# A language-model tower on one core: the graph attention of the next pass worked up to its divided values in the waits of the third and last layer, and its output projection summed with the table rows on TensorE

## The chip, the cores and the metric

The program runs on one core of a Trainium2 chip. The metric is the device time of the whole program in microseconds (us). Three executions of the kernel before took 1152.86, 1157.85 and 1159.99 us; one more execution was profiled, and all rows below come from it.

## What is computed

Eight sequences of 256 tokens go through a tower of nine blocks with 64 features; `h = h + block(layernorm(h))` after each. The part around the change is the first attention, a graph attention over 256 token rows whose allowed pairs come from an edge list. Its input depends only on the token (a vocabulary of 64), since it follows the token block directly:

```python
h = _L0_tok_ref(x, ...)                       # a table of 64 rows, looked up by token
h = h + _L0_attn_ref(_layernorm(h), edges, Wq, bq, Wk, bk, Wv, bv, Wo, bo, gamma, beta)
# _L0_attn_ref: 8 heads of 8; softmax over the allowed pairs, values, projection by Wo and bo,
# the block's own input added, layer norm with gamma and beta
h = h + _L0_ffn_ref(_layernorm(h), ...)       # lattice experts, 6 of 64
...                                           # L1 and L2: attention and experts each
h = h + _L3_attn_ref(_layernorm(h), ...)      # full attention, one head of 64
h = h + _L3_ffn_ref(_layernorm(h), ...)       # rms norm, causal attention of 4 heads, 8 experts
```

## The kernel before

The sequences are worked in four passes (`PASSES`) of two sequences each; the two are the chains `c` = 0 and 1 (`CH`), and each has two tiles of 128 rows (`TILES`). Every engine has its own program, written out by hand in the order in which it runs, and waits on named semaphores; there is no scheduler. TensorE's memory `ps` is cut into four banks per chain, `bank(c, j)`, which all blocks use in turn. All layers of one pass run one after another; a few pieces of the next pass already lie inside this one.

Of the graph attention, the scores of the next pass (`graph_counts`, `graph_scores`, `graph_max`, `graph_shift`, `graph_exp`) are made inside the L1 and L2 layers of this pass and rest in `sm`. What remains, and is done at the start of the next pass:

- `graph_rows` (TensorE): for each chain the edge counts by token (`hot`, `allow`), and the token rows by a one-hot product with two tables, `tabs[:, 0]` (the hidden rows) and `tabs[:, 1]` (the normed rows), in one product of 128 columns.
- L1760 (VectorE): `sm` times the edge counts; L1766 and L1767 copy the token rows to `h` and `xn`.
- Sixteen transposes of `sm` (TensorE), L1224 (ScalarE) copies them to `pT`, sixteen small products with `vblk` (the values), L1227 copies, four transposes back, L1773 and L1777 (VectorE) divide by the sums and write `att`.
- `features("L0_attn_out")`: four transposes, L1152 copies them to `xT`; `project` multiplies by `L0_Wo`.
- `post_norm`: L1567 adds `xn`, L1521 to L1528 are the statistics, L409 (GpSimd) the inverse root, L1571, L1573 and L1578 finish `h`.

`hold(j, n)` is n products of `ident` with `ident` into a bank that nobody reads; they stand in waits of TensorE, and go by the name `ps<-pack_early 128*128 128x128` in the profile. `mm` is L447, `turn` (a transpose) is L451. A product of type f32 shows as two records. `sequences_out` turns the last rows of the pass that ends; the closing sum of a pass is L2068.

Where the change puts the work, there are two long waits. In the L2 experts VectorE has made `gate` (L1958) and waits for the first products to mask (L1964). After the full attention of L3 (`attention(STEP["L3"], ...)`), VectorE and GpSimd work two norms in a row (L1726 to L1998) while TensorE runs 25 holds:

```python
                features("L3_qkv_in", xc, busy=25)
                project(TURN["L3_qkv_in"], xT, wide("L3_wqkv"))
```

Of the kernel before, what the change touches and what calls it, by code (L numbers as in the profile page):

```python
# [39 lines left out]
    "L0_attn_out", "L0_ffn_in", "L1_attn_in", "L1_ffn_in", "L2_attn_in", "L2_ffn_in",  # L40
# [3 lines left out]
    "L0_attn_post", "L0_ffn_pre", "L0_ffn_post", "L1_attn_pre", "L1_k", "L1_ffn_pre",  # L44
# [9 lines left out]
    "rstd_ready": 24, "l1_roped": 4, "l1_scales": 8, "a0_counts": 2, "a0_rows": 2, "a0_scores": 2,  # L54
    "a0_probsT_ps": 2, "a0_avT_ps": 2, "a0_avT": 2, "a0_av": 2, "rows_turned": 18, "projection_ready": 18, "lattice_turned": 2 * 2 * LT,
# [6 lines left out]
    "logits_exp": 6, "lattice_zT": 2 * 2 * LT, "lattice_out": 2, "l1_sq": 6, "l1_k_roped": 2, "l1_k_sq": 2, "l1_var_ps": 4, "qk_ready": 6, "l1_qT": 4, "at_probs": 24,  # L62
    "at_probsT": 24, "l3_c_used": 2, "f2_maskT": 2, "f2_relu": 2, "f4_silu": 16, "f4_hT_first": 6, "f4_hT_second": 6, "f4_yT_ps": 1, "f4_yT": 1, "f4_rows": 1,
    "hotT_ready": 2, "hot_ready": 2, "a0_pen": 2, "a0_max": 2, "a0_probs": 2, "rows_ready": 18,
    "variance_ready": 24, "logits_shifted": 6, "lattice_z": 2 * 2 * LT, "l1_q_used": 4, "qk_rows": 6, "l1_var": 6,
# [4 lines left out]
def build(nc, dram, out, cols):  # L70
    with ExitStack() as ctx:
# [161 lines left out]
        gmax = sb2("gmax", [P, 16])  # L233
        qa = pT
# [15 lines left out]
        def banks2(c, j):  # L250
# [33 lines left out]
        a0_counts, a0_rows, a0_pen, a0_scores, a0_max, a0_exp, a0_probs, a0_probsT_ps, a0_probsT, a0_avT_ps, a0_avT, a0_av = [  # L284
            sem("a0_" + n) for n in ("counts", "rows", "pen", "scores", "max", "exp", "probs", "probsT_ps", "probsT", "avT_ps", "avT", "av")]
# [101 lines left out]
        def _(pool):  # L387
# [17 lines left out]
            for i in range(PASSES):  # L405
# [18 lines left out]
                for n in ("L0_attn_post", "L0_ffn_pre", "L0_ffn_post", "L1_attn_pre", "L1_k", "L1_ffn_pre",  # L424
# [17 lines left out]
        def _(pe):  # L442
# [319 lines left out]
            def graph_rows(c):  # L762

                for t in TILES:
                    for j in TILES:
                        mm(bank(c, 3)[:, T + t * D:T + (t + 1) * D], allow[:, j, t * P:(t + 1) * P], hot[c][:, j, :],
                           start=(j == 0), stop=(j == 1))
                for t in TILES:
                    last = mm(bank(c, 3)[:, t * P:(t + 1) * P], hotT[c][0:D, t * P:(t + 1) * P],
                              tabs[:].rearrange("p a b -> p (a b)"))  # L770
                last.then_inc(a0_rows, 1)

            for i in range(PASSES):
# [9 lines left out]
                if i == 0:  # L783
                    mm(bank(1, 2)[0:D, 0:2 * D], fold_T[:, 1, :], w("L2_Wkv"))
                    mm(bank(1, 2)[0:D, 6 * D:7 * D], fold_T[:, 0, :], w("L2_Wq")).then_inc(fold_ps, 1)
                hold(2 if i == 0 else 6, 16 if i == 0 else 3)
                if i == 0:
                    pe.wait_ge(folded, 1)
                for c in CH:
                    pe.wait_ge(a0_probs, due(a0_probs, c + 1))  # L790
                    for t in TILES:
                        for hp in range(4):
                            last = turn(bank(c, t)[:, hp * P:(hp + 1) * P],
                                        sm[c][:, t, 2 * hp:2 * hp + 2, :].rearrange("p a b -> p (a b)"))
                    last.then_inc(a0_probsT_ps, 1)
                for c in CH:
                    pe.wait_ge(a0_probsT, due(a0_probsT, c + 1))
                    for t in TILES:
                        for hp in range(4):
                            r = slice(32 * hp, 32 * hp + 32)  # L800
                            last = mm(bank(c, 2)[r, t * P:(t + 1) * P], vblk_all[:, hp, :],
                                      pT[c][:, t * 512 + hp * P:t * 512 + (hp + 1) * P])
                    last.then_inc(a0_avT_ps, 1)
                    hold(0, 1 + c)
                for c in CH:
                    pe.wait_ge(a0_avT, due(a0_avT, c + 1))
                    for t in TILES:
                        last = turn(bank(c, 2)[:, T + t * P:T + (t + 1) * P], xT2[c][:, t * P:(t + 1) * P])
# [202 lines left out]
                hold(3, 4)  # L1011
# [25 lines left out]
                n = TURN["L3_attn_in"]  # L1037

# [85 lines left out]
        def _(act):  # L1124
# [89 lines left out]
            for i in range(PASSES):  # L1214
# [3 lines left out]

                if i == 0:
                    for c in CH:  # L1220
                        graph_exp(c, 0)
                for c in CH:
                    act.wait_ge(a0_probsT_ps, due(a0_probsT_ps, c + 1))
                    a(pT[c][:], banks2(c, 0).rearrange("p a b -> p (a b)"), ACT.Copy).then_inc(a0_probsT, 1)  # L1224
                for c in CH:
                    act.wait_ge(a0_avT_ps, due(a0_avT_ps, c + 1))
                    a(xT2[c][:], bank(c, 2)[:, 0:T], ACT.Copy).then_inc(a0_avT, 1)  # L1227
                features("L0_attn_out")
# [97 lines left out]
                attention(STEP["L3"], 1, 1, True, lambda s, c, e, t: 0.125, between=lambda: operands(1))  # L1326
                features("L3_qkv_in")
# [25 lines left out]
        def _(dve):  # L1353
# [160 lines left out]
            for i in range(PASSES):  # L1514
# [242 lines left out]
                for c in CH:  # L1757
                    dve.wait_ge(a0_exp, due(a0_exp, c + 1))
                    dve.wait_ge(a0_rows, due(a0_rows, c + 1))
                    v.tensor_tensor(sm[c][:], sm[c][:], bcast_mid(tv(bank(c, 3)[:, T:T + P]), 8),  # L1760
                                    ALU.mult).then_inc(a0_probs, 1)
                if i > 0:
                    dve.wait_ge(closed, due(closed, 0))
                for c in CH:
                    g = bank(c, 3)[:, 0:2 * P].rearrange("p (t a d) -> p t a d", t=2, a=2)
                    last[c] = done(v.tensor_copy(h[c][:], g[:, :, 0, :]))  # L1766
                    last[c] = done(v.tensor_copy(xn[c][:], g[:, :, 1, :]))  # L1767
                for c in CH:
                    dve.wait_ge(a0_av, due(a0_av, c + 1))
                    o = bank(c, 2)[:, T:2 * T].rearrange("p (x f) -> p x f", f=32)[:, :, 0:18].rearrange(  # L1770
                        "p x (g d) -> p x g d", g=2)
                    r = rr[c][:].rearrange("p (x g) -> p x g", g=2)
# [409 lines left out]
```

## Time and profile before

| | |
|---|---|
| three executions | 1152.86, 1157.85, 1159.99 us |
| the profiled execution | 1151.06 us, its span 1149.3 us |
| TensorE busy | 1059.2 us (92%), the holds among it |
| VectorE busy | 770.1 us (67%) |
| ScalarE busy | 519.6 us (45%) |
| GpSimd busy | 152.0 us (13%) |
| mean granted TensorE clock | 0.990 of 2.4 GHz |

The busy share of TensorE says little here, because the holds count as work. What a stage costs is read from the chain of waits and from the order in time. The outputs of the four passes start out at 341.78, 611.86, 880.38 and 1146.92 us, so a pass takes some 268 us, and there are three places at which one pass ends and the next begins.

### The profile page before, as it was taken

What the parts mean: (1) busy time and instruction counts of PE and PEld (TensorE: products, weight loads), DVE (VectorE), ACT (ScalarE), POOL (GpSimd) and SP (SyncE); (2) the same over time, 40 slices, a digit from 0 to 9 for tenths busy, and PEclk for the clock granted to TensorE, in tenths of its full rate; (3) what the DMA queues carried; (4) which work ended last, traced back from release to release, by engine and by line L of the source; (5) the groups of instructions that cost most, each with busy time, mean ns of one, the idle gap of its engine ahead of it and who ended that gap; (6) DMA issues with size and microseconds to landing.
All of it is one profiled execution on the core that took longest, in us unless ns stands there. A gap on an engine that the chain in (4) does not pass through costs nothing.

```text
span 1149.3 us, 20746 instructions
## 1 busy us (share of the span) xinstructions
PE 1059.2 (92%) x7951; PEld 757.5 (66%) x7951; DVE 770.1 (67%) x2902; ACT 519.6 (45%) x1394; POOL 152.0 (13%) x152
## 2 busy tenths in 40 slices
PE   5899899899899999899989989999989989989987
PEld 4767565677658666666657766666756866567764
DVE  7867688555577678665565778665565778844556
ACT  6714289222444259431452439631253428922244
POOL 1000340000001170000001044000100125000010
PEclk9999999999999999999999999999999999999999
DMA  8005000000001300000000500000000400000000
GB/s 228 2 1 116 1 1 2 1 1 1 1 6 40 76 1 2 1 1 1 1 1 6 116 1 1 1 1 1 1 1 6 106 11 1 1 1 1 1 1 5
DMA packets 6718, 21.46 MB, mean 19 GB/s; under 512 B 3474, under 2 KB 4307, under 8 KB 4828
## 3 DMA queue, kind: packets, MB, share of 16 engines
q1 hardware_dynamic: 6620, 20.15, 7.6%
q8 instruction: 62, 1.02, 0.4%
q14 instruction: 36, 0.29, 0.1%
HBM read 19.10 MB, written 1.05 MB: 18 GB/s over the span
## 4 chain that ended last, share of the span: by engine, by line
PE 63%; DVE 23%; ACT 6%; POOL 5%; issue 2%; DMA 1%; SPq 0%; POOLq 0%; DVEq 0%
PE ps L447 47%; PE ps L451 16%; POOL rstd L409 5%; DVE att L2054 2%; DVE parts L1521 2%; ACT pr L1198 2%; DVE qT L2054 1%; ACT pT L1133 1%; DVE xc L1968 1%; DVE mv L1525 1%; DVE xn L1560 1%; DVE att L1839 1%; DMA vecs<-in_vecs 1%; ACT prT L1188 1%; DVE mx L1700 1%
## 5 line engine op out<-in xcount | busy, mean ns | idle before, releaser
L447 PE MATMUL ps<-pack_early 128*128 128x128 f32 x1766 | 229.3, 280 | 0.2
L447 PEld LDWEIGHTS ps<-pack_early 128*128 128x128 f32 x1766 | 211.0, 193 | 11.9 <-issue 10.2
L409 POOL TENSOR_TENSOR rstd<-st,half 128x2 f32<-128x2 f32 x96 | 68.6, 728 | 903.2 <-DVE st L1528 780.8
L1172 ACT ACTIVATE pr<-ps,nb,exs 128x128 f32<-128x128 f32 (+1 forms) x256 | 126.9, 513 | 1.0 <-DVE nb L1628 1.0
L451 PE MATMUL ps<-pack_early,pr 128*128 128x128 f32 x536 | 79.2, 282 | 15.2 <-DVE pr L1638 7.4
L451 PEld LDWEIGHTS ps<-pack_early,pr 128*128 128x128 f32 x536 | 57.2, 141 | 42.5 <-DVE pr L1638 14.3
L1152 ACT ACTIVATE xT<-ps 64x256 f32<-64x256 f32 (+1 forms) x56 | 21.2, 379 | 136.3 <-PE ps L451 136.3
L1621 DVE TENSOR_REDUCE mx<-ps 128x2 f32<-128x256 f32 (+1 forms) x128 | 65.3, 552 | 15.6 <-PE ps L447 14.5
L447 PE MATMUL ps<-pack_late,xT 128*128 128x64 f32 (+4 forms) x288 | 67.3, 368 | 3.9 <-DVE sm L1847 3.7
L1638 DVE TENSOR_SCALAR pr<-pr,rr 128x128 f32<-128x128 f32 (+1 forms) x256 | 64.6, 317 | 2.3
L1243 ACT ACTIVATE zT<-ps 128x512 f32<-128x512 f32 x80 | 44.3, 595 | 39.4 <-PE ps L451 39.4
L1163 ACT ACTIVATE prT<-ps 128x768 f32<-128x768 f32 x64 | 51.9, 812 | 19.7 <-PE ps L451 14.3
L447 PE MATMUL ps<-kT,qT 64*128 64x128 f32 (+1 forms) x512 | 60.3, 355 | 0.0
L447 PEld LDWEIGHTS ps<-pack_late,xT 128*128 128x128 f32 (+1 forms) x288 | 42.4, 203 | 24.8 <-issue 14.3
L1816 DVE TENSOR_TENSOR zb<-xd,sel 128x512 f32<-128x512 f32 x80 | 50.5, 687 | 9.2 <-PE ps L451 9.0
L447 PE MATMUL ps<-prT,vv 128*64 128x256 f32 (+1 forms) x512 | 55.5, 338 | 0.0
L416 POOL TENSOR_TENSOR exs<-qsum,half 128x4 f32<-128x4 f32 (+1 forms) x32 | 51.7, 1644 | 16.2 <-DVE qsum L1854 13.4
L1172 ACT ACTIVATION_READ_ACCUMULATOR pr<-ps,nb,exs 128x1 f32 x256 | 53.3, 208 | 0.0
L447 PE MATMUL ps<-pT,pack_late 128*64 128x256 f32 (+1 forms) x256 | 49.5, 388 | 0.2 <-DVE pT L1892 0.2
L1198 ACT ACTIVATE pr<-ps,nb 128x128 f32<-128x128 f32 (+1 forms) x96 | 39.9, 432 | 18.5 <-DVE nb L1674 11.0
L447 PEld LDWEIGHTS ps<-kT,qT 64*128 64x128 f32 x512 | 34.2, 190 | 20.9 <-issue 20.9
L447 PE MATMUL ps<-w,xT 64*128 64x340 f32 x256 | 42.0, 466 | 6.2 <-DVE att L2054 6.2
(335 smaller groups left out, 1974.3 us busy)
## 6 DMA issues: line engine op xcount, KB each, us to landing
att<-prob_by_expert SPq DMA_DIRECT2D x16, 512.0 KB, 7.9
qT<-prob_by_expert SPq DMA_DIRECT2D x8, 512.0 KB, 13.6
pack_late<-in_late SPq DMA_DIRECT2D x1, 2752.0 KB
pack_early<-in_early SPq DMA_DIRECT2D x1, 704.5 KB, 5.6
w<-in_late SPq DMA_DIRECT2D x2, 340.0 KB
pack_early<-in_early SPq DMA_DIRECT2D x1, 544.0 KB
att<-in_ids SPq DMA_DIRECT2D x1, 512.0 KB
prob_by_expert<-prT SPq DMA_DIRECT2D x4, 128.0 KB, 2.2
```

Of the source, the lines that this page charges most:

```text
L409: nc.gpsimd.tensor_tensor(rstd[c][:, 0:2], st[c][:, 2, 0:2], half[:, 0:1].to_broadcast([P, 2]), ALU.pow).then_inc(rstd_ready, 1)
L416: nc.gpsimd.tensor_tensor(exs[c][:, t, lo:hi], qsum[c][:, t, lo:hi], half[:, 0:1].to_broadcast([P, hi - lo]), ALU.pow).then_inc(scales_rea ...
L447: return nc.tensor.matmul(o, l, r, start=start, stop=stop, **k)
L451: return nc.tensor.transpose(o, i, ident[0:k, 0:k])
L1163: a(prT[c][:], ps[:, 4 * c + 2:4 * c + 4, :].rearrange("p a b -> p (a b)")[:, 0:6 * P], ACT.Copy).then_inc(at_probsT, 1)
L1172: last = a(pr[c][:, 3 * P * e + at:3 * P * e + at + wd], bank(c, e)[:, at:at + wd], ACT.Exp, bias=nb[c][:, 2 * t + e:2 * t + e + 1], scale ...
L1198: last = a(pr[c][:, x:x + wd], bank(c, e)[:, at:at + wd], ACT.Exp, bias=nb[c][:, 2 * t + e:2 * t + e + 1], scale=scale(s, c, e, t), accum_ ...
L1243: a(zT[x % 2][c][:], bank(c, x % 2), ACT.Copy).then_inc(zT_ready, 1)
L1621: last[c] = done(v.tensor_reduce(mx[c][:, 2 * t:2 * t + 2], ps[:, 4 * c:4 * c + 2, at:at + wd], AX.X, ALU.max))
L1638: q = v.tensor_scalar(x, x, rr[c][:, 2 * t + e:2 * t + e + 1], None, ALU.mult)
L1816: v.tensor_tensor(zb[x % 2][c][:].rearrange("p (b a) d -> p b a d", a=2), xd[c][:, t, 0:1, :].unsqueeze(1).to_broadcast([P, 4, 2, D]), by_ ...
L2054: q = v.scalar_tensor_tensor(hid[t][c][:, x * HIDDEN3:(x + 1) * HIDDEN3], bank(c, b)[:, HIDDEN3:2 * HIDDEN3], prob[c][:, t, x:x + 1], th[c ...
```

## The change

For passes 1 to 3 the edge counts (`graph_edges`) are made in the L2 experts of the pass before, in place of four holds; the product of L1760 follows there, behind `gate` (`graph_weights`). The transposes of `sm`, the products with the values and the transposes back (`graph_values`, with its copies `graph_copies` on ScalarE) stand behind the full attention of L3, in place of 22 of the 25 holds. The division (`graph_divided`) stands on VectorE behind L1998 and writes a new buffer, `ao`. At the start of a pass there remain the transposes of `ao`, and `graph_sums`: for each chain and tile the hidden rows by `tabs[:, 0]`, and the normed rows by `tabs[:, 1]` with the projection added in the same bank. VectorE then reads `sq` (hidden rows plus beta) and `xn` from that bank (`graph_sum`). Pass 0 has all of it at its start, in the new form. The last sum of a pass goes through `x3` in place of `h`.

```diff
+            def graph_sums(ahead):
+                for c in CH:
+                    pe.wait_ge(a0_out, due(a0_out, c + 1, ahead))
+                    for t in TILES:
+                        last = turn(bank(c, 1)[0:D, t * P:(t + 1) * P], ao[c][:, t, :])
+                    last.then_inc(a0_outT_ps, 1)
+                for c in CH:
+                    for t in TILES:
+                        mm(bank(c, 0)[:, P + t * D:P + (t + 1) * D], hotT[c][0:D, t * P:(t + 1) * P], tabs[:, 0, :])
+                for c in CH:
+                    pe.wait_ge(a0_outT, due(a0_outT, c + 1, ahead))
+                    for t in TILES:
+                        mm(bank(c, 0)[:, t * D:(t + 1) * D], hotT[c][0:D, t * P:(t + 1) * P], tabs[:, 1, :],
+                           start=True, stop=False)
+                        last = mm(bank(c, 0)[:, t * D:(t + 1) * D], xT[c][0:D + 1, t * P:(t + 1) * P], w("L0_Wo"),
+                                  start=False, stop=True)
+                    last.then_inc(a0_sum_ps, 1)
...
@@ TensorE, start of a pass
-                graph_rows(0)
-                if i > 0:
-                    sequences_out()
-                graph_rows(1)
...
-                features("L0_attn_out", [att[c][:, :, 0:D] for c in CH], busy=3)
-                project(TURN["L0_attn_out"], xT, w("L0_Wo"))
+                    graph_values(0)
+                    hold(0, 3)
+                else:
+                    sequences_out()
+                graph_sums(0)
-                hold(0, 25)
+                hold(1, 25)
@@ TensorE, L2 experts
-                hold(3, 4)
+                if i + 1 < PASSES:
+                    for c in CH:
+                        graph_edges(c)
+                else:
+                    hold(3, 4)
@@ TensorE, L3
+                if i + 1 < PASSES:
+                    pe.wait_ge(a0_probs, due(a0_probs, 2, 1))
...
-                features("L3_qkv_in", xc, busy=25)
+                if i + 1 < PASSES:
+                    graph_values(1)
+                features("L3_qkv_in", xc, rest=0, busy=25 if i + 1 == PASSES else 3)
                 project(TURN["L3_qkv_in"], xT, wide("L3_wqkv"))
                 hold(0, 4)
+                if i + 1 < PASSES:
+                    pe.wait_ge(a0_out, due(a0_out, 2, 1))
@@ ScalarE, L3
                 attention(STEP["L3"], 1, 1, True, lambda s, c, e, t: 0.125, between=lambda: operands(1))
+                if i + 1 < PASSES:
+                    graph_copies(1)
                 features("L3_qkv_in")
@@ VectorE
+                def graph_sum(ahead):
+                    for c in CH:
+                        dve.wait_ge(a0_sum_ps, due(a0_sum_ps, c + 1, ahead))
+                        done(v.tensor_tensor(sq[c][:], tv(bank(c, 0)[:, P:2 * P]), bcast_heads(vecs[:, 1, :], 2), ALU.add))
+                        v.tensor_copy(xn[c][:], tv(bank(c, 0)[:, 0:P])).then_inc(a0_sum, 1)
...
+                if i == 0:
+                    graph_weights(0)
+                    graph_divided(0)
+                graph_sum(0)
+                graph_stats(0)
+                graph_normed(0)
...
@@ VectorE, L2 experts, behind gate
+                if i + 1 < PASSES:
+                    graph_weights(1)
...
@@ VectorE, L3, behind L1998
+                if i + 1 < PASSES:
+                    graph_divided(1)
```

How the instructions stand. TensorE, between the full attention of L3 and its causal attention, in pass 0; `vv,prT` are the last products of the full attention, `xc` the rows of the next one. Before:

```order
L447 MATMUL ps<-vv,prT 128x64 x4
L447 MATMUL ps<-pack_early 128x128 x25
L451 MATMUL ps<-pack_early,xc 64x128 x4
L447 MATMUL ps<-pack_late,xT 128x128 x4
```

and now:

```order
L457 MATMUL ps<-vv,prT 128x64 x4
L461 MATMUL ps<-pack_early,sm 128x128 x16
L457 MATMUL ps<-pT,vblk 32x128 x8
L457 MATMUL ps<-pack_early 128x128
L457 MATMUL ps<-pT,vblk 32x128 x8
L457 MATMUL ps<-pack_early 128x128 x2
L461 MATMUL ps<-pack_early,xT 128x128 x4
L457 MATMUL ps<-pack_early 128x128 x3
L461 MATMUL ps<-pack_early,xc 64x128 x4
L457 MATMUL ps<-pack_late,xT 128x128 x4
```

The values of the next pass stand where the holds were, ahead of the transposes of `xc`. TensorE, from the end of pass 0 to the norm of pass 1; `zb,pack_late` are the last products of the L3 experts, `xd` the rows of the norm. Before:

```order
L447 MATMUL ps<-zb,pack_late 64x256 x6
L447 MATMUL ps<-hot,allow 128x64 x4
L447 MATMUL ps<-tabs,hotT 128x128 x2
L451 MATMUL ps<-pack_early,xT 128x128 x2
L447 MATMUL ps<-hot,allow 128x64 x4
L447 MATMUL ps<-tabs,hotT 128x128 x2
L447 MATMUL ps<-pack_early 128x128 x3
L451 MATMUL ps<-pack_early,sm 128x128 x16
...
L451 MATMUL ps<-pack_early,att 64x128 x4
L447 MATMUL ps<-pack_early,xT 128x64 x4
L447 MATMUL ps<-pack_early 128x128 x25
L451 MATMUL ps<-pack_early,xd 128x128 x4
```

and now:

```order
L457 MATMUL ps<-zb,pack_late 64x256 x6
L461 MATMUL ps<-pack_early,xT 128x128 x2
L461 MATMUL ps<-pack_early,ao 64x128 x4
L457 MATMUL ps<-tabs,hotT 128x64 x5
L457 MATMUL ps<-pack_early,xT 128x64
L457 MATMUL ps<-tabs,hotT 128x64
L457 MATMUL ps<-pack_early,xT 128x64
L457 MATMUL ps<-tabs,hotT 128x64
L457 MATMUL ps<-pack_early,xT 128x64
L457 MATMUL ps<-tabs,hotT 128x64
L457 MATMUL ps<-pack_early,xT 128x64
L457 MATMUL ps<-pack_early 128x128 x25
```

What waited for `sm` and for the values is gone from here; the products with the tables are eight of 64 columns in place of four of 128, and four of them stand in turns with those of the projection. VectorE, at the end of the second norm of L3 in pass 0: the division stands between `xc` and the first reading of the projection (`v<-ps`). Before:

```order
L1998 TENSOR_TENSOR xc<-x,rstd 128x128 x2
L2005 COPY v<-ps 128x4x16
L2006 TENSOR_TENSOR kk<-ps,pack_early 128x2x96
```

and now:

```order
L2091 TENSOR_TENSOR xc<-x,rstd 128x128 x2
L1818 RECIPROCAL rr<-ps 128x16
L1822 TENSOR_TENSOR ao<-ps,rr 128x64 x2
L1818 RECIPROCAL rr<-ps 128x16
L1822 TENSOR_TENSOR ao<-ps,rr 128x64 x2
L2100 COPY v<-ps 128x4x16
L2101 TENSOR_TENSOR kk<-ps,pack_early 128x2x96
```

Two reciprocals and four products, six instructions, are what VectorE gets more in this stage.

## Rows read from the trace of the kernel before

**Rows 1.** The page: busy time of the engines, share of the span, instructions.

```profile
PE 1059.2 (92%) x7951; PEld 757.5 (66%) x7951; DVE 770.1 (67%) x2902; ACT 519.6 (45%) x1394; POOL 152.0 (13%) x152
```

**Rows 2.** The chain of waits, 336 to 352 us: start, length, what.

```profile
341.75 1.14 DVE sm L1760
...
345.20 1.03 ACT pT L1224
```

**Rows 3.** Order in time, end of pass 0: start, length, engine, line, tile, count, idle before.

```profile
340.05 0.38 ACT L1349 ACTIVATE xT<-ps 128x256 f32<-128x256 f32 x1 [2.16 <-PE ps L447]
...
340.96 0.27 PEld L447 LDWEIGHTS ps<-hot,allow 128*128 128x128 bf16 x4
...
341.27 0.52 PEld L447 LDWEIGHTS ps<-tabs,hotT 64*128 64x128 f32 x4
...
341.91 0.74 PEld L447 LDWEIGHTS ps<-pack_early 128*128 128x128 f32 x6
...
342.94 0.86 PEld L451 LDWEIGHTS ps<-pack_early,sm 128*128 128x128 f32 x8 [0.28 <-DVE sm L1760]
...
347.82 0.26 DVE L1773 RECIPROCAL rr<-ps 128x16 f32<-128x16 f32 x1 [3.01 <-PE ps L451]
...
348.67 0.36 DVE L1777 TENSOR_TENSOR att<-ps,rr 128x64 f32<-128x64 f32 x2
348.97 0.38 ACT L1152 ACTIVATE xT<-ps 64x256 f32<-64x256 f32 x1 [1.60 <-PE ps L451]
...
349.39 1.07 PEld L447 LDWEIGHTS ps<-pack_early,xT 65*128 65x128 f32 x8 [0.18 <-ACT xT L1152]
...
350.39 5.66 PEld L447 LDWEIGHTS ps<-pack_early 128*128 128x128 f32 x50
...
350.64 0.29 DVE L1567 TENSOR_TENSOR xn<-xn,ps 128x128 f32<-128x128 f32 x1 [0.26 <-PE ps L447]
350.85 0.60 DVE L1521 BATCH_NORM_STATS2 parts<-xn 128x6 f32<-128x64 f32 x4
...
351.88 1.79 POOL L409 TENSOR_TENSOR rstd<-st,half 128x2 f32<-128x2 f32 x2 [38.31 <-DVE st L1528]
...
354.10 0.60 DVE L1521 BATCH_NORM_STATS2 parts<-h 128x6 f32<-128x64 f32 x4
```

**Rows 4.** Order in time, behind the full attention of L3, pass 0.

```profile
283.40 5.80 PE L447 MATMUL ps<-pack_early 128*128 128x128 f32 x50
...
289.39 0.41 PE L451 MATMUL ps<-pack_early,xc 128*64 128x128 f32 x2 [0.19 <-DVE xc L1998]
...
289.84 0.38 ACT L1152 ACTIVATE xT<-ps 64x256 f32<-64x256 f32 x1 [7.43 <-PE ps L451]
...
291.02 0.22 DVE L2005 COPY v<-ps 128x64 f32<-128x64 f32 x1 [1.02 <-PE ps L447]
```

**Rows 5.** Order in time, L2 experts of pass 0: VectorE's long wait.

```profile
256.61 0.69 DVE L1964 TENSOR_TENSOR zb<-ps,sel 128x512 f32<-128x512 f32 x1 [7.26 <-PE ps L447]
```

**Rows 6.** Order in time, start of pass 0.

```profile
69.55 3.65 PEld L447 LDWEIGHTS ps<-pack_early 128*128 128x128 f32 x32
...
70.39 2.33 DVE L1760 TENSOR_TENSOR sm<-sm,ps 128x1024 f32<-128x1024 f32 x2
...
73.11 1.78 PEld L451 LDWEIGHTS ps<-pack_early,sm 128*128 128x128 f32 x16
```

**Rows 7.** Weight loads in the L2 experts: a product of 8 rows and 64 columns, the next.

```profile
258.55 0.40 PEld L447 LDWEIGHTS ps<-pack_late,mT 8*128 8x128 f32 x2
259.02 0.30 PEld L447 LDWEIGHTS ps<-pack_late,qT 128*128 128x128 f32 x2
```

**Rows 8.** Three stretches: length, busy time of PE, PEld, DVE, ACT, POOL, then the granted clock.

```profile
342.90:348.60 5.70, 5.56 (x65) 4.47 (x66) 2.65 (x9) 2.71 (x4) 0.00 (x0) 1.00 0.08 19
...
124.00:128.00 4.00, 1.98 (x17) 1.52 (x16) 2.81 (x18) 0.36 (x1) 1.77 (x3) 1.00 0.00 0
128.00:132.00 4.00, 4.00 (x15) 2.61 (x15) 1.90 (x10) 1.46 (x10) 0.00 (x0) 0.62 0.00 0
```

More of the change, by code:

```diff
@@ L283, in build @@
         proj_ready = sem("projection_ready")
-        a0_counts, a0_rows, a0_pen, a0_scores, a0_max, a0_exp, a0_probs, a0_probsT_ps, a0_probsT, a0_avT_ps, a0_avT, a0_av = [
-            sem("a0_" + n) for n in ("counts", "rows", "pen", "scores", "max", "exp", "probs", "probsT_ps", "probsT", "avT_ps", "avT", "av")]
+        a0_counts, a0_edges, a0_pen, a0_scores, a0_max, a0_exp, a0_probs, a0_probsT_ps, a0_probsT, a0_avT_ps, a0_avT, a0_av = [
+            sem("a0_" + n) for n in ("counts", "edges", "pen", "scores", "max", "exp", "probs", "probsT_ps", "probsT", "avT_ps", "avT", "av")]
+        a0_out, a0_outT_ps, a0_outT, a0_sum_ps, a0_sum, a0_var, a0_rstd = [
+            sem("a0_" + n) for n in ("out", "outT_ps", "outT", "sum_ps", "sum", "var", "rstd")]
         shifted = sem("logits_shifted")
@@ new lines, in _ @@
+            for i in range(PASSES):
+                if i == 0:
+                    graph_counts(0)
+                    graph_scores(0, 0, (bank(0, 1), bank(1, 1)))
+                    graph_scores(0, 1, (bank(0, 0), bank(1, 0)))
+                    for c in CH:
+                        graph_edges(c)
+                    mm(bank(1, 2)[0:D, 0:2 * D], fold_T[:, 1, :], w("L2_Wkv"))
+                    mm(bank(1, 2)[0:D, 6 * D:7 * D], fold_T[:, 0, :], w("L2_Wq")).then_inc(fold_ps, 1)
+                    hold(2, 16)
+                    pe.wait_ge(folded, 1)
+                    graph_values(0)
[3 more added lines that the diff above has]
+                graph_sums(0)
@@ L1221, in _ @@
                         graph_exp(c, 0)
[L1222 to L1228, printed above, removed]
+                    graph_copies(0)
+                graph_turned(0)
                 n = TURN["L0_ffn_in"]
@@ L1764, in _, with graph_weights @@
[L1764 to L1772, printed above, removed]
-                    last[c] = done(v.reciprocal(r, o[:, :, :, 8]))
+                def graph_weights(ahead):
+                    for c in CH:
+                        dve.wait_ge(a0_exp, due(a0_exp, c + 1, ahead))
+                        dve.wait_ge(a0_edges, due(a0_edges, c + 1, ahead))
+                        v.tensor_tensor(sm[c][:], sm[c][:], bcast_mid(tv(bank(c, 3)[:, T:T + P]), 8),
+                                        ALU.mult).then_inc(a0_probs, 1)
@@ new lines, in graph_divided @@
+                def graph_divided(ahead):
+                    for c in CH:
+                        dve.wait_ge(a0_av, due(a0_av, c + 1, ahead))
+                        o = bank(c, 1)[:, T:2 * T].rearrange("p (x f) -> p x f", f=32)[:, :, 0:18].rearrange(
+                            "p x (g d) -> p x g d", g=2)
+                        r = rr[c][:].rearrange("p (x g) -> p x g", g=2)
+                        last[c] = done(v.reciprocal(r, o[:, :, :, 8]))
+                        after(last[c])
+                        for t in TILES:
+                            x = slice(4 * t, 4 * t + 4)
+                            q = v.tensor_tensor(ao[c][:, t, :].rearrange("p (x g d) -> p x g d", x=4, g=2), o[:, x, :, 0:8],
+                                                r[:, x, :].unsqueeze(3).to_broadcast([P, 4, 2, 8]), ALU.mult)
+                        q.then_inc(a0_out, 1)
@@ L2058, in _ @@
                 for c in CH:
-                    last[c] = done(v.tensor_tensor(h[c][:], h[c][:], x3[c][:], ALU.add))
+                    last[c] = done(v.tensor_tensor(x3[c][:], h[c][:], x3[c][:], ALU.add))
                 for part in range(6):
```

125 lines of the change are left out of this document (74 added, 51 removed), and 2 rows, old and new, of the table A_PASS.

## The prediction

> **What bounds the kernel now.** The page's first block [rows 1] shows TensorE at 92% and every other engine far below. That figure misleads, since the holds (products that nobody reads) are part of it. So I went on to the chain of waits at a place where one pass ends and the next begins, and then to the order in time there. The chain walks from engine to engine: VectorE's product with the edge counts, 1.14 us of it for the first chain [rows 2], then transposes, ScalarE's copy, 1.03 us [rows 2], values, transposes, division, transposes, projection. No engine bounds this stretch; its length is the number of hand-overs. In order of time [rows 3] ScalarE's last copy of the old pass ends at 340.05 + 0.38 = 340.43 us, and the statistics of the graph attention's sum start at 350.85: 10.4 us, in which a whole pass waits for two short chains. The other two changes of pass are alike. The two places that receive the work are waits. Behind the full attention of L3 TensorE runs holds from 283.40 for 5.80 us, and its next real work starts at 289.39; ScalarE is idle 7.43 us before 289.84 [rows 4]. In the L2 experts VectorE is idle 7.26 us before 256.61 [rows 5].
>
> **What leaves the change of pass, and what remains.** I build the new stretch from 340.43 on, all from [rows 3]. A copy hands over to TensorE in about 0.05 us (the copy at 348.97 ends at 349.35, its reader starts at 349.39). Two transposes of the last rows and four of the divided values follow with nothing to wait for: six f32 transposes at 0.11 us a record (8 records load in 0.86 us) are some 0.65 us, to 341.13. ScalarE copies both chains meanwhile, 0.38 us each, by 341.9, and TensorE needs longer than that for the products ahead, so the copies are hidden. Then come 12 products of 64 columns: four by the hidden table, four by the normed one, four by `L0_Wo`, 24 records. Records of one shape follow each other at 0.11 us: four with the tables load in 0.52 us, the last alone takes 0.19. That is 24 x 0.11 = 2.64 us.
>
> To that I add a price for shape. A load normally begins before the one ahead of it is over (pitch 0.11, length 0.19, so 0.08 us of overlap). Around the products of 64 rows it does not: the products before them load from 340.96 to 341.23 and the table loads start at 341.27; these end at 341.79 and the hold's load starts at 341.91 [rows 3]. Between products of 64 columns, going from 8 rows to 128, the gap is 0.07 us (258.95 to 259.02) [rows 7]. With the lost overlap a switch costs 0.12 us on the way in and 0.15 to 0.20 on the way out. The projection's 65 rows count as a full height: its loads ran into the hold's without a gap (349.39 + 1.07 = 350.46 against 350.39) [rows 3]. The new order switches four times in and four times out, 4 x 0.12 + 4 x 0.15 = 1.1 us. The last product is issued at 341.13 + 2.64 + 1.1 = 344.85; 0.25 us later VectorE can read, as now (holds from 350.39, VectorE from 350.64). Now VectorE needs one addition of 0.29 us a chain, and starts the statistics 0.21 us after it began; then it needs two such, 0.41 us. Statistics at 345.5 in place of 350.85: **5.35 us saved**.
>
> The switch is where the Trainium skill speaks against this change. Its page "TensorEngine Tiling (Array Packing)", section "Key Properties", says that changing the tiling mode, not just the tile, drains TensorE. By that rule the alternating products are dear; without the switches the sum below would be 1138.5 in place of 1143, and with them doubled 1147.5. The gaps in the rows agree with the rule in kind, and I take their size.
>
> From the statistics to the finished `h` it is now 350.85 to 354.10, 3.25 us. The additions of beta (two L1573) are out of it, so GpSimd's pair of roots sets it: 1.79 us here [rows 3], of which I expect 1.4 to 1.8 to stay. I take **0.25 us** (0 to 0.4). The 25 holds (5.66 us of loads) end inside the 6.1 us to the next real work, as now.
>
> **What the L2 experts pay.** Eight short edge products take the place of four holds, two groups like the one at 340.96 (0.27 us each), where TensorE waits for VectorE anyway. The product of L1760, twice 1.18 us, lands in the 7.26 us of idle time, and its inputs, the exponentials and the edge counts, are made well before. I cost both at nothing; 4.9 us of cover are left. TensorE's new wait for it ahead of L3 has long been met when it is reached.
>
> **What L3 pays.** The sequence of the values can be read where it stands now: its transposes start at 342.94, the last three holds start to load before 348.6, 5.6 us in all, with 0.28 us of waiting for `sm` in it [rows 3] that falls away. From 283.4 it therefore ends at about 288.8, against 289.39 for the next rows [rows 4]: hidden by **0.6 us**, and ScalarE's copies (2.2 us and twice 0.38) by their 7.43 us. Behind the wait TensorE's order is as before. On VectorE the division takes 347.82 to 349.03, 1.21 us [rows 3], and stands in front of L2005, which waits only 1.02 us for its projection [rows 4]. So L2005 and the key and query rows behind it, for which TensorE waits, come 0.1 to 0.3 us later: **0.15 us lost** in each of three passes. TensorE's wait for the division lies ahead of those same rows, and is met before them.
>
> **Pass 0.** It keeps the whole sequence and pays the new sums. The table products ahead of the 16 holds go (four groups like the 0.52 us one, two of which stood there with their gaps, some 1.1 us), the holds start that much earlier, and the transposes, which began at 73.11, can begin at 72.0. The second chain's `sm` is ready at 70.39 + 2.33 = 72.72 [rows 6] and TensorE reaches it at 72.9. Gain 1.1. The tail is longer by 16 records (1.76), the switches (1.1) and VectorE's 0.2, less 0.3 that now passes in waits and 0.1 behind: 2.7. **Net 1.6 us lost.**
>
> **The sum.** 3 x (5.35 + 0.25 - 0.15) = 16.35; less 1.6 is 14.8 us. Against the profiled execution, 1151.06, that gives 1136.3. The median of the three runs stands at 1157.85, 0.6% above it, so I forecast 1157.85 - 14.9 = **1143 us**. Bounds: with no price for a switch 19.9 us are saved (1138). With 0.41 us a switch (the 0.33 us gap seen by products of 256 columns, plus the overlap), it is 3.3 us in place of 1.1 in four places, 9 less: 6 us saved (1152). The rows with 64 columns are the nearest, and I stay by them.
>
> **Rivals.**
>
> *The sums run without the switch price.* All twelve products read 64 or 65 rows and the loads may overlap after all. For it: the 64 columns are half of those behind the 0.12 gap. Against it: the gap exists for 64 columns too [rows 7]. 1138.5 us.
>
> *The cover in L3 is too short.* The values end 0.6 us ahead of the next rows by my reading. They meet the tail of the attention on ScalarE, and the four transposes wait on three copies in a row; if one hand-over more shows, or the holds behind it do not fit, the rows wait and all that follows with them. 1 to 2 us a pass: 1146 to 1149 us.
>
> *The clock falls, and the kernel is slower.* The 22 holds that go kept TensorE busy for 5.8 of 6 us. Between 124 and 128 us, where it was busy for only 1.98 of 4 us, a granted clock of 0.62 followed, a stretch at the 1.2 GHz level [rows 8]. If that happened from 289 us on, TensorE's 18 us of work up to 311 us would take up to twice as long; with it on two thirds of the chain that is up to 12 us a pass, and the change becomes a loss from 5 us a pass on. With 8 us a pass: 1167 us. Against it: the same sequence at the change of pass, 5.56 us busy of 5.7, ran at 1.00 [rows 8]. The Trainium skill's page "TensorE: Matmul & The Clock Gate", section "Part 4: PE-mode transpose", says that transposes do not count as TensorE being busy for the gate; by that, 20 of the new instructions would keep nothing warm, and this rival is what would follow. The row just named, mostly transposes at full clock, does not bear it out, though holds stood around it.
>
> *The change does not do what it says*, the values being made late because `sm` or a bank is not free. Every wait that stands in front of the sequence was met more than 10 us earlier or lies inside the attention itself, so I give it no chance of its own beyond the second rival.
>
> **How the numbers follow.** The forecast's mechanism 0.62 (1140 to 1147), no switch price 0.16, cover too short 0.15, the clock 0.05, the rest 0.02. The three runs before spread over 7 us, and the new median will have some 3 us of that too. From 1135 to 1150 us holds the first three but for their edges, some 0.8. A difference under 1%, about 11.6 us, can hardly be told from none with this kernel: that border is 1146.3. The forecast lies below it with most of its own range, the first rival wholly, half of the second. Faster 0.77, within 1% 0.18, slower 0.05.
>
> **What the new profile would show.** The output of pass 0 starts out at about 341.5 + 1.6 + 0.15 and that of pass 1 some 264.5 us later, where it was 270.1. The copy L1349's end to the new statistics' start: 5.1 us, with the table and projection products at about 3.7 us from first to last; 2.7 would speak for the first rival. Behind the full attention TensorE's last hold ends before the transposes of `xc`, whose distance to the attention's end stays 6.0 us; more speaks for the second. The granted clock of that stretch and the 20 us behind it stays 1.00. VectorE's L2005 comes 0.1 to 0.3 us later than now. I would be wrong if a stage that now overlaps the start of a pass, such as the loads that carry the lattice's probabilities, set its pace by something outside the pass; those loads start from values of the pass itself, so they should move with it.

## The result and the profile after

| | median us | lowest to highest | executions |
|---|---|---|---|
| before | 1154.87 | 1148.92 to 1161.00 | 20 |
| after | 1146.97 | 1141.73 to 1155.93 | 20 |

The ratio is 0.9941, with a 95% interval of 0.9918 to 0.9965: 0.4 to 0.8% faster, some 6.8 us, where 14.8 were forecast. The median lies inside the forecast's range (1135 to 1150), but only about half of the expected gain arrived (6.8 us by the ratio, 7.9 between the two medians). The profiled execution of after took 1141.73 us, its span 1139.9 against 1149.3 us, and its mean granted clock 0.981 against 0.990. The last pair was the first sign of where the rest went.

The page's first and last-chain lines for after, which answer to [rows 1]:

```profile
PE 1047.7 (92%) x7791; PEld 750.4 (66%) x7791; DVE 766.3 (67%) x2886; ACT 518.4 (45%) x1394; POOL 150.8 (13%) x152
...
PE 65%; DVE 22%; ACT 6%; POOL 4%; issue 2%; POOLq 0%; DVEq 0%
```

Nothing stands out here. I went to a pair of landmarks that lies around each start of a pass in every version: the issue of a pass's output, and the issue of the store of the lattice's probabilities (in the program's next block). SyncE's DMA issues in the kernel before, start in us:

```profile
94.14 0.47 SPq L370 DMA_DIRECT2D prob_by_expert<-prT  x1
...
341.78 0.42 SPq L379 DMA_DIRECT2D tower_out<-pack_early  x1
364.31 0.46 SPq L370 DMA_DIRECT2D prob_by_expert<-prT  x1
```

and in the changed one:

```profile
96.17 0.47 SPq L373 DMA_DIRECT2D prob_by_expert<-prT  x1
...
341.83 0.42 SPq L382 DMA_DIRECT2D tower_out<-pack_early  x1
360.09 0.46 SPq L373 DMA_DIRECT2D prob_by_expert<-prT  x1
...
605.73 0.41 SPq L382 DMA_DIRECT2D tower_out<-pack_early  x1
625.49 0.46 SPq L373 DMA_DIRECT2D prob_by_expert<-prT  x1
...
872.26 0.38 SPq L382 DMA_DIRECT2D tower_out<-pack_early  x1
891.99 0.46 SPq L373 DMA_DIRECT2D prob_by_expert<-prT  x1
```

Before, output to store is 22.53 us at each of the three starts. After, it is 18.26, 19.76 and 19.73: 4.3, 2.8 and 2.8 us saved, 9.8 in all, where the forecast's terms for this stretch were 5.6 each. Pass 0 reaches its store 2.0 us later, but that figure flatters the change. The setup ahead of it does not take the same time in each execution. VectorE's first reduction of the graph scores (`gmax`), which stands ahead of the work that the change moves, starts in the trace of before at

```profile
65.01 1.29 DVE L1738 TENSOR_REDUCE gmax<-ps 128x8 f32<-128x512 f32 x2 [3.61 <-PE ps L447]
```

and in that of after at

```profile
63.07 1.29 DVE L1786 TENSOR_REDUCE gmax<-ps 128x8 f32<-128x512 f32 x2 [3.13 <-PE ps L457]
```

In the trace of e4 below, whose code is that of the changed kernel up to there, it starts at 68.67. From this reduction to the store it is 29.13 us before and 33.10 after: pass 0 pays 4.0 us. So the spans differ by 9.8 at the starts, less 4.0 in pass 0, plus 1.9 of setup, plus 1.6 in the stretches from a store to the next output. Both traces have short falls of the clock in those stretches, mostly at other places in each, so that these 1.6 us can't be put down to the change.

The order in time at the end of pass 0, after, answers to [rows 3]:

```profile
340.41 0.38 ACT L1397 ACTIVATE xT<-ps 128x256 f32<-128x256 f32 x1 [2.16 <-PE ps L457]
...
341.65 1.19 PEld L457 LDWEIGHTS ps<-tabs,hotT 64*128 64x128 f32 x10 [0.20 <-issue]
...
342.90 0.30 PEld L457 LDWEIGHTS ps<-pack_early,xT 65*128 65x128 f32 x2
343.27 0.30 PEld L457 LDWEIGHTS ps<-tabs,hotT 64*128 64x128 f32 x2
...
345.51 7.03 PEld L457 LDWEIGHTS ps<-pack_early 128*128 128x128 f32 x50
...
346.26 0.59 DVE L1838 BATCH_NORM_STATS2 parts<-xn 128x6 f32<-128x64 f32 x4
...
349.13 0.60 DVE L1569 BATCH_NORM_STATS2 parts<-h 128x6 f32<-128x64 f32 x4
...
352.46 0.47 PEld L461 LDWEIGHTS ps<-pack_early,xd 128*128 128x128 f32 x4
```

The steps are where they were expected: the copy's end to the statistics is 5.47 us (340.79 to 346.26), 10.4 before, and two records with their change of height take 0.365 us. But the 50 records of the 25 holds take 7.03 us, in [rows 3] 5.66. The next transposes, of `xd`, start 3.3 us after the statistics of `h`; before, the same step was 2.4 us. The holds, which fill a wait and should cost nothing, have become the thing waited for. The chain of waits says so with one line:

```profile
340.85 0.88 PE ps L461 x6
341.72 11.02 PE ps L457 x74
352.74 0.23 PE ps L461 x2
```

From 341.72 on there is no other engine in the chain for 11 us: 24 records of sums and 50 of holds. The reason is in the clock (columns: length, busy time of PE, PEld, DVE, ACT, POOL, granted clock):

```profile
341.00:345.00 4.00, 4.00 (x28) 3.40 (x27) 0.97 (x4) 0.65 (x2) 0.00 (x0) 1.00 0.15 33
345.00:349.00 4.00, 4.00 (x22) 3.88 (x22) 2.94 (x20) 0.00 (x0) 1.41 (x2) 0.58 0.00 0
...
609.00:614.00 5.00, 5.00 (x23) 4.77 (x23) 3.29 (x22) 0.00 (x0) 1.41 (x2) 0.50 0.00 0
```

It falls to the 1.2 GHz level while the sums run or right behind them, in all four passes (from about 78.7, 345.0, 607.8 and 874.0 us on), and stays there for some 3 us in pass 1 and for 6 to 7 us in the three others. Before, these stretches ran at 1.00. TensorE was not idle; it had been working through the sums.

The stretch in L3 that receives the values, answering to [rows 4]:

```profile
283.76 1.92 PE L461 MATMUL ps<-pack_early,sm 128*128 128x128 f32 x16
...
288.47 0.83 PE L457 MATMUL ps<-pack_early 128*128 128x128 f32 x6
...
289.75 0.41 PE L461 MATMUL ps<-pack_early,xc 128*64 128x128 f32 x2 [0.45 <-DVE xc L2091]
...
291.39 0.21 DVE L2100 COPY v<-ps 128x64 f32<-128x64 f32 x1
...
294.17 0.66 PE L461 MATMUL ps<-pack_early,kd 128*128 128x128 f32 x4 [0.60 <-DVE kd L2108]
```

From the first product behind the attention to the transposes of `xc` it is 5.99 us, as in [rows 4]. The holds end before. VectorE's first reading comes 1.64 us behind the transposes (1.63 before). Its granted clock was 1.00:

```profile
283.80:289.80 6.00, 5.31 (x67) 4.37 (x66) 4.22 (x25) 2.60 (x4) 2.48 (x4) 1.00 0.00 0
289.80:311.00 21.20, 17.88 (x141) 11.79 (x142) 13.36 (x54) 12.36 (x42) 0.24 (x1) 1.00 0.00 1
```

And in the L2 experts, answering to [rows 5], the product with the edge counts took part of VectorE's idle time, of which 4.99 us are left:

```profile
256.96 0.69 DVE L2057 TENSOR_TENSOR zb<-ps,sel 128x512 f32<-128x512 f32 x1 [4.99 <-PE ps L457]
```

### The profile page after: what moved, and what is told of

It is laid out like the page before. It is cut to its first block, busy times and chain, and to the rows that moved or that the text cites. A ratio compares the mean times of both kernels' runs of the same rounds, so it can differ in the third digit from the quotient of the medians.

```text
span 1139.9 us, 20413 instructions
## 1 busy us (share of the span) xinstructions
PE 1047.7 (92%) x7791; PEld 750.4 (66%) x7791; DVE 766.3 (67%) x2886; ACT 518.4 (45%) x1394; POOL 150.8 (13%) x152
## 4 chain that ended last, share of the span: by engine, by line
PE 65%; DVE 22%; ACT 6%; POOL 4%; issue 2%; POOLq 0%; DVEq 0%
PE ps L457 50%; PE ps L461 15%; POOL rstd L412 4%; DVE att L2149 2%; ACT pr L1236 2%; DVE qT L2149 1%; DVE parts L1569 1%; ACT pT L1171 1%; DVE xc L2061 1%; DVE xn L1608 1%; DVE att L1930 1%; ACT prT L1226 1%; DVE mv L1573 1%; DVE pr L1686 1%; DVE mx L1748 1%
## 5 line engine op out<-in xcount | busy, mean ns | idle before, releaser
L457 PE MATMUL ps<-pack_early 128*128 128x128 f32 x1574 | 214.5, 288 | 0.2
L457 PEld LDWEIGHTS ps<-pack_early 128*128 128x128 f32 x1574 | 197.9, 201 | 11.1 <-issue 9.5
L412 POOL TENSOR_TENSOR rstd<-st,half 128x2 f32<-128x2 f32 x88 | 61.8, 716 | 753.8 <-DVE st L1576 633.2
L1190 ACT ACTIVATE xT<-ps 64x256 f32<-64x256 f32 (+1 forms) x48 | 18.2, 379 | 113.8 <-PE ps L461 113.8
L457 PE MATMUL ps<-pack_late,xT 128*128 128x64 f32 (+4 forms) x288 | 64.4, 359 | 4.9 <-DVE sm L1938 3.7
```

Of the source, the lines that this page charges most:

```text
L412: nc.gpsimd.tensor_tensor(rstd[c][:, 0:2], st[c][:, 2, 0:2], half[:, 0:1].to_broadcast([P, 2]), ALU.pow).then_inc(rstd_ready, 1)
L457: return nc.tensor.matmul(o, l, r, start=start, stop=stop, **k)
```

## The experiments

The theory after this reading: (A) the new sums bring the clock down, by the changes of height between 64 and 65 rows, and that costs about as much as the gaps do. Its rival (B): the clock falls because the transposes, copies and holds that stood ahead of the sums are gone from there. Every ratio below is taken to the kernel before, run on the same chip.

**e1: no change of height.** The lower half of a `tabs` of 128 rows is zero, and `hotT` is zero there already.

```diff
-        tabs = sb("tabs", [D, 2, D])
+        tabs_all = sb("tabs", [P, 2, D])      # memset to zero in the setup
+        tabs = tabs_all[0:D]
...
-   mm(bank(c, 0)[:, P + t * D:P + (t + 1) * D], hotT[c][0:D, t * P:(t + 1) * P], tabs[:, 0, :])
+   mm(bank(c, 0)[:, P + t * D:P + (t + 1) * D], hotT[c][:, t * P:(t + 1) * P], tabs_all[:, 0, :])
```

> The changed kernel with the table products made over all 128 rows (the rows above 64 are zero in both operands), so that none of the twelve products at a pass's start has another height. Same results. Theory A, the clock falls to 0.5 because of the form of the sums (64 rows in turns with 65): the granted clock stays at 1.00 from the sums to the next transposes in all passes, the products follow each other without gaps (24 records in some 2.7 us in place of 3.9), the transposes of the normed rows are no longer late by 0.9 us; 2.5 to 3.5 us a pass less than the changed kernel, ratio to the kernel before 0.982 to 0.985. Theory B, the clock falls because the transposes, copies and holds that stood ahead of the sums are gone: it falls all the same, and only the 1.1 us of gaps a pass go, ratio 0.990.

Measured: ratio 0.9845 (0.9806 to 0.9885). Output to store is 16.05, 16.10 and 16.05 us:

```profile
339.56 0.42 SPq L383 DMA_DIRECT2D tower_out<-pack_early  x1
355.61 0.46 SPq L374 DMA_DIRECT2D prob_by_expert<-prT  x1
```

The sums run without a gap, a pair of records every 0.22 us, the holds take 5.66 us again, and the clock stays up:

```profile
340.97 0.30 PEld L458 LDWEIGHTS ps<-tabs,hotT 128*128 128x128 f32 x2
341.19 0.30 PEld L458 LDWEIGHTS ps<-pack_early,xT 65*128 65x128 f32 x2
...
341.86 5.66 PEld L458 LDWEIGHTS ps<-pack_early 128*128 128x128 f32 x50
...
341.00:349.00 8.00, 7.66 (x67) 7.21 (x66) 5.87 (x36) 0.41 (x2) 2.79 (x4) 1.00 0.03 6
```

So the form of the sums holds the missing time; theory B falls, since nothing ahead of the sums was altered. The changes of height cost as [rows 3] and [rows 7] had let one expect. The Trainium skill, page "TensorEngine Tiling (Array Packing)", section "Key Properties", says that changing the tiling mode drains TensorE; 0.365 us for a pair with a change and 0.22 us without agree with it in kind.

**e2: the sum given back to VectorE.** The early values stay. Two table products of 128 columns a chain, in a bank of their own, in place of four of 64; VectorE reads them while the projection runs and adds it.

```diff
+   for t in TILES:
+       last = mm(bank(c, 3)[:, t * P:(t + 1) * P], hotT[c][0:D, t * P:(t + 1) * P],
+                 tabs[:].rearrange("p a b -> p (a b)"))
+   last.then_inc(a0_rows, 1)
...
-   last = mm(..., xT[c][0:D + 1, t * P:(t + 1) * P], w("L0_Wo"), start=False, stop=True)
+   last = mm(..., xT[c][0:D + 1, t * P:(t + 1) * P], w("L0_Wo"))
...
+   v.tensor_tensor(xn[c][:], xn[c][:], tv(bank(c, 0)[:, 0:P]), ALU.add).then_inc(a0_sum, 1)
```

> The changed kernel with the early values kept and the sum given back to VectorE: per tile one table product of 128 columns and 64 rows into another bank, read by VectorE while the projection runs, and the projection added by VectorE. Same results. 16 records in place of 24, two changes of height in place of eight. Theory A: clock at 1.00 at the pass's start, 3 to 4 us a pass less than the changed kernel, ratio to before 0.978 to 0.983. Theory B: the clock still falls, 1.5 to 2 us a pass less, ratio 0.986 to 0.990.

Measured: 0.9801 (0.9764 to 0.9837). Output to store 15.39 us each time, 7.1 us under the kernel before, clock 1.00 there:

```profile
338.67 0.42 SPq L383 DMA_DIRECT2D tower_out<-pack_early  x1
354.06 0.46 SPq L374 DMA_DIRECT2D prob_by_expert<-prT  x1
```

The early work (edge counts, weights, values and division) carries the whole gain, with the norm's shorter tail; the sum on TensorE is a loss against the sum on VectorE.

**e3: the other half, nearly alone.** The new sums, with values, copies and division back at the start of every pass, and the 25 holds back in L3. The edge counts and weights stay early.

```diff
                 else:
                     sequences_out()
+                    graph_values(0)
+                    hold(0, 3)
                 graph_sums(0)
...
-                if i + 1 < PASSES:
-                    graph_values(1)
-                features("L3_qkv_in", xc, rest=0, busy=25 if i + 1 == PASSES else 3)
+                features("L3_qkv_in", xc, busy=25)
```

> The changed kernel with the values, their copies and the division back at the start of every pass and the 25 holds back in L3; the edge counts and weights stay early and the new sums stay. Same results. Theory A: the clock falls at the sums here too, since transposes and holds stand ahead of them as in pass 0 of the changed kernel; 1.6 us a pass of longer sums plus 1.5 to 2.5 us of slow clock, less the 1.1 us of weights made early: ratio to before 1.006 to 1.012. Theory B: the clock stays up in passes 1 to 3, ratio 1.002 to 1.004.

Measured: 1.0075 (1.0045 to 1.0106), slower than before, as theory A had it. Output to store 25.59, 23.02 and 24.05 us. Here holds and transposes do stand ahead of the sums, and the clock falls all the same at three of the four starts:

```profile
347.00:350.00 3.00, 2.85 (x22) 2.21 (x21) 0.87 (x5) 0.75 (x2) 0.00 (x0) 1.00 0.04 8
350.00:357.00 7.00, 7.00 (x33) 6.56 (x33) 4.43 (x31) 0.00 (x0) 1.46 (x2) 0.58 0.00 0
```

The start of pass 2 kept 1.00 and is the 23.02: against it, the falls are worth 2.6 us at pass 1 and 1.0 us at pass 3.

**e4: 14 holds behind the sums** in place of 25.

```diff
-                hold(1, 25)
+                hold(1, 14)
```

> The changed kernel with 14 holds in place of 25 behind the sums. If the holds are late only because they run at the lower clock (7.1 us for 25), the transposes behind them start with their rows, 0.9 us earlier in each pass: 3 to 4 us less than the changed kernel, ratio 0.991. If fewer holds keep the clock down for longer, the products and the 17 holds behind them are slow as well and nothing is gained or some 2 us are lost a pass.

Measured: 0.9894 (0.9848 to 0.9940), against 0.9941 for the changed kernel. The two intervals overlap, so by itself this is a likely gain and no more; the trace bears it out, with output to store at 17.56, 17.77 and 18.02 us, 0.7 to 2.0 us less. The clock fell as before, and at the start of pass 2 even the 14 holds took 6.00 us. The holds were part of the cost only because they ran slowly.

**e5: the time of the gaps without the gaps.** e1 with five holds between its sums.

```diff
+   hold(3, 1)
    for t in TILES:
+       hold(3, t)
        mm(bank(c, 0)[:, t * D:(t + 1) * D], hotT[c][:, t * P:(t + 1) * P], tabs_all[:, 1, :], start=True, stop=False)
        last = mm(..., w("L0_Wo"), start=False, stop=True)
    last.then_inc(a0_sum_ps, 1)
+   hold(3, 1 - c)
```

> The kernel of e1 (table products over all 128 rows) with five holds set between its sums at the start of each pass, 5 x 0.23 = 1.16 us, which is what the gaps of the changed kernel take there. It has the length of the changed kernel's sums without their gaps, so its distance to e1 is the price of the time, and its distance to the changed kernel the price of the clock. Theory A (the clock falls at the gaps, and that costs about half of the loss): granted clock at 1.00 at the starts of passes, from one output's start to the store of the lattice's probabilities 17.2 us in each pass (e1 16.05, the changed kernel 18.3 to 19.8), ratio to before 0.988 to 0.990. The rival: the longer row of products itself brings the clock down, or the clock costs nothing; then it stands at 18.3 us and more a pass, or the ratio is that of the changed kernel, 0.994.

Measured: 0.9862 (0.9816 to 0.9908). The profile is of this kernel's longest execution (1153.45 us against a median of 1141.42), so only its starts of pass are read; its long falls of the clock lie elsewhere, from about 153 and 955 us on. They are 17.16, 17.16 and 17.22 us, at full clock:

```profile
348.83 0.42 SPq L383 DMA_DIRECT2D tower_out<-pack_early  x1
365.99 0.46 SPq L374 DMA_DIRECT2D prob_by_expert<-prT  x1
...
348.00:352.00 4.00, 4.00 (x38) 4.00 (x37) 0.97 (x4) 0.65 (x2) 0.00 (x0) 1.00 0.15 33
352.00:358.00 6.00, 6.00 (x55) 5.91 (x53) 4.62 (x32) 0.00 (x0) 2.61 (x4) 1.00 0.01 3
```

Pass 0 kept 1.00 too, and from its first reduction of the graph scores to its store it is 30.52 us:

```profile
65.18 1.29 DVE L1791 TENSOR_REDUCE gmax<-ps 128x8 f32<-128x512 f32 x2 [3.68 <-PE ps L458]
...
95.70 0.47 SPq L374 DMA_DIRECT2D prob_by_expert<-prT  x1
```

That splits the 3.2 us between e1 (16.07 in the mean) and the changed kernel (19.25): 1.1 us are the time of the gaps, 2.1 us the clock.

**e8: all products 64 rows high.** It tells the gaps from the height, which e1 had changed together. The projection's row of biases is left out, so this kernel's results are not those of the reference.

```diff
-   last = mm(..., xT[c][0:D + 1, t * P:(t + 1) * P], w("L0_Wo"), start=False, stop=True)
+   last = mm(..., xT[c][0:D, t * P:(t + 1) * P], w("L0_Wo")[0:D, :], start=False, stop=True)
```

> The changed kernel with the projection over 64 rows too, so that its bias row is left out and all twelve products of the sums are 64 rows high: no change of height between them, only one on the way in and one on the way out. It tells the gaps from the height. If the granted clock falls because of the gaps between products of unlike height, it stays at 1.00 at the starts of passes and the output-to-store stretch is about 16.3 us, ratio to before 0.985. If it falls because the products are only 64 rows high or 64 columns wide, it falls here as in the changed kernel, the stretch is 17.5 to 19 us, ratio 0.990 or above.

Measured: 0.9900 (0.9858 to 0.9941), output to store 17.41, 19.04 and 19.04 us. There are no gaps (pairs every 0.22 us, as in e1), and the clock falls at all four starts:

```profile
341.00 0.38 PE L457 MATMUL ps<-pack_early,xT 64*128 64x64 f32 x2
341.22 0.38 PE L457 MATMUL ps<-tabs,hotT 64*128 64x64 f32 x2
...
602.09 0.44 PE L461 MATMUL ps<-pack_early,xT 128*128 128x128 f32 x2 [0.48 <-ACT xT L1397]
...
603.00:606.00 3.00, 3.00 (x24) 3.00 (x24) 0.54 (x3) 0.43 (x2) 0.00 (x0) 0.87 0.23 49
606.00:611.00 5.00, 5.00 (x24) 4.88 (x25) 4.23 (x30) 0.00 (x0) 1.87 (x3) 0.50 0.00 0
```

Here theory A loses its mechanism: the changes of height cost their gaps and nothing more. TensorE had been busy without a break for 3.1 us when the clock fell: from 602.09, behind a wait of 0.48 us, to about 605.2, and from 602.89 on with products 64 rows high. e1 has the same order, pace and count of products and the same wait of 0.48 us ahead of them, with the tables 128 rows high and the row of biases in place, and there it does not fall:

```profile
603.29 0.44 PE L462 MATMUL ps<-pack_early,xT 128*128 128x128 f32 x2 [0.48 <-ACT xT L1398]
```

**e6, e7 and e9: the version that beats both.** e6 is e2 with tables of 128 rows and 22 holds. e7 (25 holds) sets transposes and table products ahead of the old pass's last transposes, and VectorE's reading of the rows ahead of its closing sum. e9 is e7 with 22 holds.

```diff
                 else:
+                    graph_ahead(0)            # transposes of ao, table products
                     sequences_out()
-                graph_sums(0)
+                graph_sums(0)                 # the projection alone
...
+                if i + 1 < PASSES:
+                    graph_rows_read(1)        # sq and xn, VectorE
                 dve.wait_ge(f4_rows, due(f4_rows, 1))
```

> The kernel of e2 (sum on VectorE) with its table products over all 128 rows, and 22 holds behind the sums in place of 25. Without a change of height the two gaps around the table products go, 0.2 to 0.3 us a pass, and the holds no longer end on the edge of the next rows, up to 0.1 us: about 1 us in all against e2, ratio 0.979; no measurable difference is the likelier outcome. If 22 holds let the clock fall, 2 us a pass are lost, ratio 0.986.

> The kernel of e6 with 25 holds, and with the transposes of the divided values and the table products set ahead of the last transposes of the old pass, into TensorE's wait for ScalarE's copy, and with VectorE's reading of the table rows ahead of its closing sum. The wait of 0.9 us is filled with 1.4 us of work that stood behind it: 0.5 to 0.8 us a pass less than e6, three times, 1.5 to 2.4 us in all, ratio 0.978. The output of a pass starts out about 0.5 us later and the stretch behind it is 14.2 us in place of 15.4. If ScalarE's copies are what ends last, nothing is gained.

> The kernel of e7 with 22 holds in place of 25 behind the sums: no change to e7 that can be measured is expected, ratio 0.976, since the holds end about as the rows come; if they ended behind them, up to 0.3 us a pass are won. It also repeats e7's reading of the best version against the kernel before.

Measured: e6 0.9782 (0.9739 to 0.9824), e7 0.9759 (0.9719 to 0.9798), e9 0.9750 (0.9705 to 0.9795), the last at a median of 1127.43 us. Output to store is 14.99 us in e6 and 13.5 us in e7 and e9, where 14.2 was expected; of that difference only part is a gain, since the output itself starts out 0.9 us later (0.5 expected). From the start of the last down projections to the statistics it is 4.80 us in e6 (336.48 to 341.28) and 4.22 in e7 (338.05 to 342.27), 0.58 us a pass. The three ratios can't be told from each other, but all three lie below the changed kernel's interval.

| output to store, us | pass 1 | pass 2 | pass 3 | ratio |
|---|---|---|---|---|
| before | 22.53 | 22.53 | 22.52 | |
| after | 18.26 | 19.76 | 19.73 | 0.9941 |
| e3, sums alone | 25.59 | 23.02 | 24.05 | 1.0075 |
| e8, all 64 rows | 17.41 | 19.04 | 19.04 | 0.9900 |
| e4, 14 holds | 17.56 | 17.77 | 18.02 | 0.9894 |
| e5, e1 with 5 holds | 17.16 | 17.16 | 17.22 | 0.9862 |
| e1, full height | 16.05 | 16.10 | 16.05 | 0.9845 |
| e2, sum on VectorE | 15.39 | 15.39 | 15.39 | 0.9801 |
| e6 | 14.99 | 15.00 | 14.99 | 0.9782 |
| e7 | 13.49 | 13.50 | 13.50 | 0.9759 |
| e9 | 13.48 | 13.48 | 13.48 | 0.9750 |

Each kernel was traced in one execution only, and a fall is not equally long each time. The mean granted clock of the whole program is on record for every execution and shows the same split. Its median is 0.978 in the changed kernel, 0.980 in e8 and 0.976 in e4; it is 0.986 to 0.987 in the kernel before, 0.985 in e1 and 0.988 in e5 without its longest execution.

## Why the prediction held in part and missed in part

*What leaves the change of pass.* Right, and right in size. Statistics start 5.47 us behind the copy where 5.1 were worked out, and the price of a change of height, read from three rows, was 0.365 us a pair measured against 0.36 of the sum. The first rival (sums without that price) is out. From the statistics to `h` it was 2.87 us, where 3.0 was taken. With the clock up the stretch would be 17.2 us (e5), 5.35 us under before; the forecast's terms come to 5.6. One bound was added up wrongly: without the price of a change 14.8 + 4 x 1.1 = 19.2 us would be saved, not 19.9. The forecast does not hang on it.

*The L2 experts* cost nothing, as said. *L3* cost nothing measurable where 0.15 us a pass was put down (VectorE's first reading came 0.01 us later, not 0.1 to 0.3), and the second rival (cover too short) is out: the holds ended before the rows came.

*Pass 0.* With the clock up 1.4 us would be lost (30.52 us in e5 against 29.13 before) where 1.6 was forecast. Measured were 4.0; the other 2.6 are the clock's fall at 78.7 us.

*The step that failed* is the one that costed the holds behind the sums, as work that ends "inside the 6.1 us to the next real work, as now". It assumed that the clock stays at 1.00. A fall of the clock was among the rivals, but at the wrong place: I looked where holds were taken away, in L3, and gave it 0.05. There the clock held. The Trainium skill's page "TensorE: Matmul & The Clock Gate", section "Part 4: PE-mode transpose", by which transposes do not count as busy in the same way, had been weighed for that place; 20 transposes stood in those 6 us, and the granted clock was 1.00, so the fall that the rival drew from it did not come. The fall came where the sums stand. It slowed the holds behind them, and in passes 0, 2 and 3 the last of the sums too. It cost 1.1, 2.6 and 2.5 us at the starts of passes 1 to 3 (18.26, 19.76 and 19.73 against e5's 17.16, 17.16 and 17.22) and 2.6 us in pass 0, 8.8 us in the traced execution. Without it the change would have saved 3 x 5.35 - 1.4 = 14.7 us, which is what was forecast. Less 8.8 that leaves 5.9, and the ratio gives 6.8 (4.0 to 9.5 by its interval).

*Luck.* The forecast's 1143 us lies only 4 us from the measured 1146.97, though its gain is 8 us too large. It started from 1157.85, the median of three executions of before; that of twenty is 1154.87, and the two errors offset each other in part. The distance of the outputs of passes 0 and 1, 263.9 us where 264.5 was forecast, agrees by luck as well: it holds the 1.1 us of the fall, and 1.9 us less from store to output that are not the change's.

*That the sum on TensorE is worth doing at all* was never asked. The forecast costed the change as a whole; split, the early work is worth 2% (e2) and the sum on TensorE takes 1.4 points of it back.

Open is why products 64 rows high bring the clock down here. e2 has eight records 64 rows high and 128 columns wide, where the changed kernel has sixteen and e8 twenty-four of 64 columns, and it kept 1.00 at the starts of its passes. e3 has the sixteen and kept 1.00 at one start of four. So such products do not always bring it down. What decides it, no run here measured.

## What to carry to other kernels

Split a change that moves work and reshapes it, and cost the halves apart: here the move gave 2% and the new shape took most of it back. Products that are added on a path need their clock checked as well as their length, and here it was small ones of part height that it fell at; zeros in the unused rows made them full height at no cost in time. Filler work is free only while its speed is what it was when its count was chosen: in the chain of waits, a long piece of an engine's own fillers is the sign that it no longer is.

## What the runs showed of the hardware

The granted clock fell to the 1.2 GHz level during unbroken TensorE work: in e8 it was 1.00 up to about 605.2 us, TensorE was busy without a break from 602.09 on, from 602.89 with f32 products of 64 rows and 64 columns, and it was 0.50 from 606 to 611. The same sums with table products of 128 rows, of which the upper 64 are zeros (e1), take the same time, 0.22 us a pair, and the clock stays at 1.00. I had expected it to follow waits of TensorE, as in [rows 8].

A change between 64 and 65 rows costs about 0.14 us at 64 columns (0.365 against 0.22 us a pair), in either direction.
